# Attention output by eight matmuls a unit inside the up product, two down banks, and VectorE's result and residual at other steps

### What is the reference?

```python
x = x + _L0_xattn_ref(_layernorm(x), ctx_512, ctx_512, q_norm_w, k_norm_w, w_out)
x = x + _L0_ffn_ref(_layernorm(x), gate_w, up_w, down_w)

# attention: 16 heads of 32 channels, 4 key/value heads, rms norm, rotary angles
scores = jnp.einsum('bgnqd,bgkd->bgnqk', qg, k) * scale
attn = jax.nn.softmax(jnp.where(causal, scores, -1e30), axis=-1)
out = jnp.einsum('bgnqk,bgkd->bgnqd', attn, v)      # then out @ w_out.T

# feed-forward: every operand rounded to fp8 in blocks of 32 (_mx_dequant)
gate = _mx_linear(x2d, gate_w)                      # 512 -> 2048
up = _mx_linear(x2d, up_w)
h = jax.nn.silu(gate) * up
out = _mx_linear(h, down_w)                         # 2048 -> 512
```

### What was edited?

The two float16 parts of a unit's values now lie side by side (2 x 33 columns). A matmul with the high part of the probabilities takes both at once, one with the low part takes the high values only, and the two partial sums stand in different columns of the bank, which a new reduction on VectorE adds up. These eight matmuls are issued two at a time ahead of each k of the up product instead of twelve in a row behind it. The down product alternates between `bk_acc` and `bk_pt`, and VectorE takes its result one step later. The residual and its statistics move from a step with c % 4 == 2 to the end of the step before it, except in the setup. The low part of the values is made by GpSimd from values that ScalarE has scaled in place, where VectorE did both in one operation. SyncE issues the load of x and the context at the end of its step instead of near its start, and the store of the result one step later.

```diff
         qc = carve(NQK * HD).rearrange("p (h d) -> p h d", d=HD)
         qs = carve(NQK * HD).rearrange("p (h d) -> p h d", d=HD)
         parts = [carve16(NQK * 4 * HD).rearrange("p (h w d) -> p h w d", w=4, d=HD) for _ in range(2)]
-        vpart = [[carve16(136)[:, 0:NK * KD].rearrange("p (g d) -> p g d", d=KD) for _ in range(2)]
-                 for _ in range(2)]
+        vboth = [carve16(NK * 68).rearrange("p (g d) -> p g d", d=68) for _ in range(2)]
+        vpart = [(both[:, :, 0:KD], both[:, :, KD:2 * KD]) for both in vboth]
         qkt = [carve16((NR + 1) * P).rearrange("p (h t) -> p h t", t=P) for _ in range(2)]
         sm = [carve(NR * P).rearrange("p (h t) -> p h t", t=P) for _ in range(2)]
         nmax = [carve(NR) for _ in range(2)]
...
         t_banks = (bk_gate, bk_up, bk_pt)
         hmax_ps = bk_up[:, 0:NB]
         xmax_ps = bk_row[:, 0:NB]
-        o_ps = bk_qo[:, 352:352 + NR * 36].rearrange("p (h d) -> p h d", d=36)
+        o_ps = bk_qo[:, 0:NR * 68].rearrange("p (h d) -> p h d", d=68)
+        osum = bk_qo[:, 288:288 + NR * 34].rearrange("p (h d) -> p h d", d=34)[:, :, 0:KD]
+        accs = (bk_acc, bk_pt)
 
 
         consts_in = sem("consts_in")
...
-                # the load of x and the context: SyncE, behind the transposes of qkt
+                # the same, at the end of SyncE's step
                 if tile_live(-7):
                     ...
                     ge(sp, v_ready, b + kc + 7 - 4)
                     sp.dma_start(xt[par], x_rows[bass.ds(at, P), :]).then_inc(x_in[par], 16)
                     sp.dma_start(ct[par], ctx_rows[bass.ds(at, P), :]).then_inc(x_in[par], 16)
-                if c % 4 == 3 and ffn_live(b, c - 7):
+                if c % 4 == 0 and ffn_live(b, c - 8):
                     ...
                     sp.dma_start(out_rows[bass.ds(at, P), :], yout[m]).then_inc(y_out[m], 16)
...
                     last.then_inc(g_ready, 1)
                     ge(pe, hst, 2 * b + 2 * c)
-                    for k in range(KT):
-                        last = three(bk_up[:], rows[:, k, :], rows[:, KT + k, :], up_t[:, 0, k, cols],
-                                     up_t[:, 1, k, cols], k == 0, k == KT - 1)
-                    last.then_inc(u_ready, 1)
                 if unit(4):
                     if (kc - 4) % 4 == 0:
                         ge(pe, v_ready, b + kc - 4 + 4)
                     ge(pe, pt_in[(kc - 4) % 2], turned(b, kc - 4))
                     ge(pe, ao_ready, b + kc - 4)
-                    u, tile = (kc - 4) % 4, pt[(kc - 4) % 2]
-                    vh, vl = vpart[((kc - 4) // 4) % 2]
-                    for n in range(NR):
-                        last = three(o_ps[:, n, 0:KD], tile[:, n, :], tile[:, NR + n, :],
-                                     vh[:, u, :], vl[:, u, :], True, True)
-                    last.then_inc(o_ready, 1)
+                for k in range(KT):
+                    if unit(4):
+                        u, tile = (kc - 4) % 4, pt[(kc - 4) % 2]
+                        both = vboth[((kc - 4) // 4) % 2]
+                        pe.matmul(o_ps[:, k, 0:2 * KD], tile[:, k, :], both[:, u, 0:2 * KD],
+                                  start=k == 0, stop=False, skip_group_check=True)
+                        last = pe.matmul(o_ps[:, k, 0:KD], tile[:, NR + k, :], both[:, u, 0:KD],
+                                         start=False, stop=k == NR - 1, skip_group_check=True)
+                        if k == NR - 1:
+                            last.then_inc(o_ready, 1)
+                    if ffn_live(b, c):
+                        last = three(bk_up[:], rows[:, k, :], rows[:, KT + k, :], up_t[:, 0, k, cols],
+                                     up_t[:, 1, k, cols], k == 0, k == KT - 1)
+                        if k == KT - 1:
+                            last.then_inc(u_ready, 1)
                 if unit(1):
...
                 if ffn_live(b, c - 2):
                     j = (c - 2) % J
+                    acc = accs[((c - 2) // 4) % 2]
                     if j == 0:
-                        ge(pe, yout_ready, b + c - 2)
+                        ge(pe, yout_ready, b + c - 2 - 4)
                     ge(pe, hpart_in[c % 2], turned(b, c - 2))
                     tile = hpart[c % 2]
                     for n in range(KT):
-                        last = three(bk_acc[:], tile[:, n, :], tile[:, KT + n, :], down_t[:, 0, KT * j + n, :],
+                        last = three(acc[:], tile[:, n, :], tile[:, KT + n, :], down_t[:, 0, KT * j + n, :],
                                      down_t[:, 1, KT * j + n, :], j == 0 and n == 0, j == J - 1 and n == KT - 1)
...
                     ge(act, x_in[par], dma_count(b, kc) * 2)
                     ge(act, o_ready, b + kc - 4)
+                    nc.scalar.activation(ct[par], ct[par], ACT.Identity, scale=FV).then_inc(vs_ready, 4)
+                    ge(act, vs_ready, b + kc + 4)
                     nc.scalar.activation(vpart[par][0][:, :, 0:HD], ct[par].rearrange("p (g d) -> p g d", d=HD),
-                                         ACT.Identity, scale=FV).then_inc(vhi_ready, 4)
+                                         ACT.Copy).then_inc(vhi_ready, 4)
                 if tile_live(12):
...
                     nc.gpsimd.tensor_tensor(part[:, NH:NQK, 1, :], qc[:, NH:NQK, :], part[:, NH:NQK, 0, :],
                                             ALU.subtract).then_inc(qlo_ready, 4)
+                if tile_live(1):
+                    par = ((kc - 1) // 4) % 2
+                    ge(pool, vhi_ready, b + kc - 1 + 4)
+                    nc.gpsimd.tensor_tensor(vpart[par][1][:, :, 0:HD], ct[par].rearrange("p (g d) -> p g d", d=HD),
+                                            vpart[par][0][:, :, 0:HD], ALU.subtract).then_inc(v_ready, 4)
                 if tile_live(13):
...
                 def tile_live(p):
                     return (kc - p) % 4 == 0 and (live or 0 <= b + kc - p < STEPS)
+                early = not live and b + c < 0
+                def residual(p):
+                    xpar = ((kc - p) // 4) % 2
+                    ge(v, w_ready, b + kc - p + 4)
+                    ge(v, xr_in[xpar], dma_count(b, kc - p))
+                    ge(v, x1_out[xpar], dma_count(b, kc - p) - 16)
+                    v.scalar_tensor_tensor(x1[xpar], bk_row[:], FW, xr[xpar], ALU.mult, ALU.add
+                                           ).then_inc(x1_ready, 4)
+                def residual_stats(p):
+                    xpar = ((kc - p) // 4) % 2
+                    ge(v, x1_ready, b + kc - p + 4)
+                    ge(v, xn2_ready, b + kc - p)
+                    v.bn_stats(bst2[:, 0:6], x1[xpar]).then_inc(st2, 2)
+                    ge(v, st2, b + kc - p + 2)
+                    v.sem_inc(v_waited, 1)
+                    v.bn_aggr(mv2[:, 0:2], bst2[:, 0:6]).then_inc(st2, 2)
+                    ge(v, st2, b + kc - p + 4)
+                    ge(v, rstd2_ready, b + kc - p)
+                    v.tensor_scalar(arg2[:, 0:1], mv2[:, 1:2], EPS, None, ALU.add).then_inc(arg2_ready, 4)
                 if tile_live(8):
                     ge(v, aoh_ready, b + kc - 8 + 4)
                     v.tensor_tensor(aop[:, 1, :], ao[((kc - 8) // 4) % 2], aop[:, 0, :], ALU.subtract
                                     ).then_inc(aol_ready, 4)
-                if (c - 6) % 4 == 0 and ffn_live(b, c - 6):
-                    m = ((c - 6) // 4) % 2
-                    ge(v, x1f_in[m], dma_count(b, c - 6))
-                    ge(v, d_done, b + c - 6 + 4)
-                    ge(v, y_out[m], dma_count(b, c - 6) - 16)
-                    v.scalar_tensor_tensor(yout[m], bk_acc[:], FO, x1f[m], ALU.mult, ALU.add
+                if (c - 7) % 4 == 0 and ffn_live(b, c - 7):
+                    m = ((c - 7) // 4) % 2
+                    ge(v, x1f_in[m], dma_count(b, c - 7))
+                    ge(v, d_done, b + c - 7 + 4)
+                    ge(v, y_out[m], dma_count(b, c - 7) - 16)
+                    v.scalar_tensor_tensor(yout[m], accs[m][:], FO, x1f[m], ALU.mult, ALU.add
                                            ).then_inc(yout_ready, 4)
...
                     ge(v, z_ready, b + c)
                     v.scalar_tensor_tensor(y, bk_ht[:], SNAP_FLOOR, y, ALU.max, ALU.subtract).then_inc(q_ready, 1)
-                if tile_live(1):
-                    par = ((kc - 1) // 4) % 2
-                    ge(v, vhi_ready, b + kc - 1 + 4)
-                    v.scalar_tensor_tensor(vpart[par][1][:, :, 0:HD], ct[par].rearrange("p (g d) -> p g d", d=HD), FV,
-                                           vpart[par][0][:, :, 0:HD], ALU.mult, ALU.subtract).then_inc(v_ready, 4)
-                if tile_live(10):
-                    xpar = ((kc - 10) // 4) % 2
-                    ge(v, w_ready, b + kc - 10 + 4)
-                    ge(v, xr_in[xpar], dma_count(b, kc - 10))
-                    ge(v, x1_out[xpar], dma_count(b, kc - 10) - 16)
```

(52 more changed lines are left out.)

### What does the profiler show before the change?

How to read it: one execution, slowest core, us unless ns; L and a number is a source line. 1 busy time by engine, 2 the same in 40 slices (tenths; PEclk the granted TensorE clock), 3 DMA queues, 4 the chain that set the end, 5 groups by cost and what they waited for, 6 DMA issues and landing times.

```text
span 1356.2 us, 26045 instructions
## 1 busy us (share of the span) xinstructions
PE 1225.8 (90%) x7296; PEld 602.6 (44%) x7296; DVE 1111.4 (82%) x2203; ACT 757.2 (56%) x1585; POOL 1038.9 (77%) x966
## 2 busy tenths in 40 slices
PE   0454549999999999999999999999999999999997
PEld 0233324444444444444444444444444444444442
DVE  7999778888888888888888888888888888876553
ACT  1667774565665666555555555556556556543221
POOL 3878996887888888887888888888888878765552
PEclk9975769999999999999999999999999999999998
DMA  9845744667666566655566566655666666663222
GB/s 315 308 112 131 170 94 90 122 129 139 132 134 129 128 127 128 134 128 129 130 136 129 127 124 134 129 127 129 137 133 133 130 116 133 128 127 79 62 55 55
DMA packets 467286, 177.40 MB, mean 131 GB/s; under 512 B 431904, under 2 KB 436384, under 8 KB 466208
## 3 DMA queue, kind: packets, MB, share of 16 engines
q1 hardware_dynamic: 467232, 176.77, 58.9%
HBM read 55.05 MB, written 16.78 MB: 53 GB/s over the span
## 4 chain that ended last, share of the span: by engine, by line
PE 67%; DVE 11%; POOL 9%; issue 7%; ACT 3%; DMA 2%; POOLq 0%; DVEq 0%; ACTq 0%; SPq 0%
PE bk_acc L646 6%; PE bk_gate L646 6%; PE bk_up L648 6%; PE bk_up L646 6%; PE bk_gate L647 6%; PE bk_up L647 6%; PE bk_gate L648 6%; PE bk_acc L648 6%; PE bk_acc L647 6%; DVE area L1138 2%; PE bk_row L646 2%; PE bk_row L647 2%; PE bk_row L648 2%; PE bk_s L618 2%; POOL area L843 2%
## 5 line engine op out<-in xcount | busy, mean ns | idle before, releaser
L708 ACT ACTIVATE bk_ht<-area 128x512 f32<-128x512 f32 x128 | 77.0, 602 | 291.6 <-POOL area L858 291.6
L848 POOL TENSOR_TENSOR area<-area 128x512 f16<-128x512 f32 x128 | 148.1, 1157 | 100.1 <-ACT area L737 100.1
L843 POOL TENSOR_TENSOR area<-area 128x512 f32<-128x512 f32 x128 | 135.6, 1059 | 110.4 <-DVE area L999 110.3
L646 PE MATMUL bk_acc<-down_t,area 128*128 128x512 f16 x512 | 195.0, 381 | 6.7 <-DMA area<-area 6.7
L646 PE MATMUL bk_gate<-gate_t,area 128*128 128x512 f16 x512 | 194.6, 380 | 1.6 <-DMA area<-area 0.9
L647 PE MATMUL bk_acc<-down_t,area 128*128 128x512 f16 x512 | 194.8, 380 | 0.0
L648 PE MATMUL bk_acc<-down_t,area 128*128 128x512 f16 x512 | 194.8, 380 | 0.0
L647 PE MATMUL bk_gate<-gate_t,area 128*128 128x512 f16 x512 | 194.6, 380 | 0.0
L648 PE MATMUL bk_gate<-gate_t,area 128*128 128x512 f16 x512 | 194.5, 380 | 0.0
L646 PE MATMUL bk_up<-up_t,area 128*128 128x512 f16 x512 | 194.0, 379 | 0.0
L647 PE MATMUL bk_up<-up_t,area 128*128 128x512 f16 x512 | 194.0, 379 | 0.0
(11 more groups left out here) (187 smaller groups left out, 2759.1 us busy)
## 6 DMA issues: line engine op xcount, KB each, us to landing
area<-in_x_dram SPq DMA_DIRECT2D x64, 256.0 KB, 3.0
area<-area SPq DMA_TRANSPOSE x576, 3.1
x_scratch<-area SPq DMA_DIRECT2D x32, 256.0 KB, 2.2
area<-x_scratch SPq DMA_DIRECT2D x32, 256.0 KB, 3.0
out_dram<-area SPq DMA_DIRECT2D x32, 256.0 KB, 2.2
gate_t<-in_L_ffn_gate_w_dram SPq DMA_DIRECT2D x4, 1024.0 KB, 9.5
up_t<-in_L_ffn_up_w_dram SPq DMA_DIRECT2D x1, 4096.0 KB, 19.2
down_t<-in_L_ffn_down_w_dram SPq DMA_DIRECT2D x1, 4096.0 KB, 21.1
```

Source lines behind the costliest of these rows:

```text
L646: pe.matmul(dst, lhs_hi, rhs_hi, start=start, stop=False)
L843: nc.gpsimd.tensor_tensor(blocks(hd), blocks(yq[(c - 1) % 2]), spread(hm[(c - 1) % 2], NB), ALU.mult).then_inc(hd_ready, 1)
L848: nc.gpsimd.tensor_tensor(hdp[:, 1, :], hd, hdp[:, 0, :], ALU.subtract).then_inc(hlo_ready, 1)
```

### How fast was the old version?

| | value |
|---|---|
| device time, median of 3 executions | 1358.63 us (1354.26 to 1358.71) |
| the profiled execution's own time | 1357.95 us |
| its span | 1356.2 us |
| TensorE matmuls busy | 1225.8 us, 90% |
| TensorE weight loads busy | 602.6 us, 44% |
| VectorE busy | 1111.4 us, 82% |
| GpSimd busy | 1038.9 us, 77% |
| ScalarE busy | 757.2 us, 56% |
| TensorE's mean granted clock | 0.961 of full speed |
| chain that ended last | TensorE 67%, VectorE 11%, GpSimd 9%, issue 7% |

### Did it help?

Slower: a run takes 1.9% more time than it did.

The changed kernel takes 1382.87 us (median of 4, 1382.19 to 1383.32) against 1357.36 us before: a ratio of 1.0192, 95% interval 1.0176 to 1.0208. It is 25.5 us slower; 10 us faster was forecast.

The account below looks back on a forecast made before the run. After the setup TensorE, busy for all 400 us between 600 and 1000, was taken to set the end. Sum: 1358.6 - 11 (116 units' saving) + 1 (setup) = 1348.5 us, range 1342 to 1357.

Parts of the forecast that it names:

- TensorE sets the end, so only what shortens or stalls its stream counts: Steps after the setup: TensorE busy all 400 us from 600 to 1000, against VectorE 86% and GpSimd 81%.
- the 11 us of gain: Steps 0 to 115, where TensorE is the limit: 116 of 128 units each save 0.09 to 0.10 us.
- Eight matmuls instead of twelve save 0.09 to 0.10 us a unit: Attention-output matmuls: four of 66 columns (28 ns) and four of 33 (26 ns), 0.22 us in place of 0.31.
- the feared exposed weight load: Short matmuls woven among long ones each expose 0.10 us: +0.5 us for each of 116 units, about 1415 us; slower 0.08.
- The extra reduction costs about 1 us in the setup: Other 12 units, in the setup: VectorE's extra reduction, less the split handed to GpSimd and ScalarE, costs perhaps 1 us.
- The matmuls keep 0.7 us of slack in their earlier wait: Before the up product, matmuls wait earlier for VectorE's previous result; an extra reduction of perhaps 0.35 us leaves 0.7 us.
- The steps that lose the residual or the result gain some: Slack of the matmuls' wait for VectorE: steps losing the residual or VectorE's result gain some, no size given.
- The second bank removes a wait that costs nothing: Down product: the second down bank removes a wait that costs nothing today, so no term in the sum.

### Why was the prediction wrong?

**The main cause.** The change lengthened a loop through GpSimd, ScalarE and VectorE that was already nearly as long as TensorE's stream. A tile (four steps) needed 35.8 us of TensorE's stream, and the loop needs 35.67 us, measured with the eight woven matmuls and no new work on the loop. That is 0.10 to 0.15 us of room in a tile. Into this loop the change put two things. VectorE's result of the down product (0.74 us) now stands ahead of the rounding in the one step where GpSimd waits for that rounding: the time from GpSimd's product `hd`, with which it opens a step's feed-forward work, of step 2 to that of step 3 (c % 4) went from 8.39 us, or 8.51 us with two hold-ups by TensorE in the mean, to 9.05 us. GpSimd got the split of the values (0.43 us) in a stretch in which it waits only for ScalarE: from step 1 to 2, 10.45 became 10.76 us. Put into the kernel before with nothing else but the second bank and SyncE's order, the two made it 1380.3 us, 23.7 us more than before, where the whole change loses 25.5; the result without the split made it 1372.6 us. With the result alone put back, the changed kernel took 1372.4 instead of 1382.9 us. Of the 24.2 us between the two profiled executions, 17.3 lie in 88 steady steps, 6.1 ahead of them and 0.8 behind them.

**"TensorE sets the end, so only what shortens or stalls its stream counts."** This is the step that failed, and with it the 11 us of gain. It is true that TensorE was busy for all of 400 us. That says who was last, and nothing of how far behind the next loop was. The prediction took busy shares of 86% for VectorE and 81% for GpSimd as room; but work on a loop of dependent operations has no room in proportion to its engine's idle time. GpSimd was idle up to 2.1 us ahead of its products, waiting for VectorE, in steps where VectorE had next to no gap itself.

**"Eight matmuls instead of twelve save 0.09 to 0.10 us a unit."** Right in size: 0.22 instead of 0.31 us. The short matmuls follow one another after about 30 ns in the weave as well, so the feared exposed weight load, and 1415 us with it, did not come. The Trainium skill, TensorE: Matmul & The Clock Gate, Back-to-back issue gap, has an issue floor of about 25 ns for matmuls of 1 to 64 columns; the traces agree, with 26 ns for 33 columns. But the 11 us never reached the end. With the woven matmuls alone the kernel took 1362.0 us, a tile 35.80 us as before; with the reduction left out too, 35.67 us and 1355.5 us, the same as before within 0.1%. So of 0.33 us a tile saved, 0.15 at most could be had, and the new reduction of 0.43 us a step took that.

**"The extra reduction costs about 1 us in the setup."** It cost 3.2 us ahead of GpSimd's 13th product `hd` (331.0 us with it, 327.8 without), where the prediction had VectorE and GpSimd set the pace; this term was too small. Twelve units at 0.43 us are 5 us; the split's way to GpSimd was meant to pay most of that, but with it the start was 0.7 us longer (329.7 against 329.1 us, beside the moved result). The changed kernel's whole start is 6.1 us longer.

**"The matmuls keep 0.7 us of slack in their earlier wait."** This failed once a tile. With the woven matmuls alone TensorE lost 0.17 us a tile ahead of them, waiting for VectorE; without the reduction nothing. In the changed kernel it is 0.16 us a tile, but there the loop sets the pace and TensorE is 6% of the chain that ended last, so this is no cause of the loss.

**"The steps that lose the residual or the result gain some."** Step 2 lost the result's 0.74 us, but VectorE's rounding for that step was done 2.2 us before GpSimd took it up even with the result there (728.71 and 730.94 us in the kernel before), so nothing came of it; in step 3 GpSimd waits for the rounding, and there the result fell. The residual at the end of step 1 took VectorE's room there as well, as far as the runs single it out: with the split back on VectorE beside it, the time from step 2 to 3 was 10.17 us and the kernel took 1402.2 us, where the same split beside the moved result, but without the moved residual, leaves 9.05 us.

**"The second bank removes a wait that costs nothing."** Nothing contradicts it, but its own price, SyncE's order and the moved residual by itself were not tried. The result's 15.6 us over the kernel before contain the first two, and 12.2 of them lie in the 88 steady steps. The last 2.6 us, between 1380.3 and 1382.9, came with the woven matmuls, their reduction and the residual; in the traces these two kernels differ by 0.6 us in the 88 steps and by 3.5 us ahead of them, where the reduction alone cost 3.2 us. How they divide was not tried.

**How the profile could have told.** The Trainium skill, Perfetto Trace Analysis, Identifying the Most-Contended Engine, says that TensorE's matmul busy share is no good measure of how close it is to its limit. The traces agree: in the changed kernel the share stays high, with TensorE busy for 395.5 of 400 us, 98.9%, while a tile takes 36.6 us for 35.5 us of stream, 97%. The wait list hides most of it, as the modelled end of a matmul lies 0.17 us behind the start of the next. The distance of the loop was to be read in the trace of the kernel before. GpSimd has stretches of 8.03 and 10.39 us with no gap but its waits for ScalarE. And from 633 to 741 us the gate products of one step start every 35.76 us, the operation of VectorE that frees their bank every 35.66 us: the others ran ahead of TensorE by 0.10 us a tile, until VectorE once in ten tiles waited 1.00 us for TensorE.

### What carries over to other kernels?

When one engine is busy throughout, measure the runner-up before crediting a saving: cut the trace at one operation of the next busiest engine, follow what each stretch waits for, and take the sum as the floor. Where the runner-up drifts ahead of the busy engine, as by 0.10 us in 35.76 here, the drift is the room. Work moved between steps or engines is priced by where it lands on that loop and not by the busy share of the engine: 0.74 us of VectorE was free in one step and cost 0.66 us in the next. And moves that were made together have to be judged together: the split on GpSimd cost 7.7 us where the residual stood as before, and undoing it cost 19 us where the residual had been moved into its room.

### What did the runs show of the hardware?

One VectorE operation on 128x512, the low part of the normed input, took from 0.69 to 1.69 us, and how long it took goes by where it starts behind one of GpSimd's operations of 1.16 us:

| kernel | starts behind GpSimd's start | takes | ends behind GpSimd's start |
|---|---|---|---|
| before, with the eight woven matmuls and their reduction | 1.02 us | 0.69 us | 1.71 us |
| changed | 0.54 us | 1.16 us | 1.70 us |
| changed, with the split back on VectorE | 0.25 us | 1.46 us | 1.71 us |
| before, once, at 625.86 us | 0.01 us | 1.69 us | 1.70 us |

It ends at the same distance each time, as if it took 0.69 us and could begin only when GpSimd's operation was nearly done. GpSimd's next operation, which starts while VectorE's runs, is stretched in turn: L863, 1.16 us in two steps of the tile, took 1.61 us beside it, and 1.74 us in a third step. The Trainium skill, SBUF — State Buffer, SBUF: two separate sides, says that a VectorE operation with two SBUF inputs and a GpSimd operation that reads SBUF share a pair of ports, which the one that starts first holds for its whole instruction. L1084, L859 and L863 of the changed kernel all read two tiles of SBUF, and the times agree with such a lock; no run here changed the inputs to test it. The rows of the first three kernels of the table, pair by pair, with GpSimd's next operation in the changed kernel:

```profile
701.39 1.16 POOL L854 TENSOR_TENSOR area<-area 128x512 f16<-128x512 f32 x1 [0.82 <-ACT area L743]
702.41 0.69 DVE L1071 SCALAR_TENSOR_TENSOR area<-area 128x512 f16<-128x512 f32 x1
...
711.83 1.16 POOL L859 TENSOR_TENSOR area<-area 128x512 f16<-128x512 f32 x1 [0.82 <-ACT area L746]
712.37 1.16 DVE L1084 SCALAR_TENSOR_TENSOR area<-area 128x512 f16<-128x512 f32 x1 [0.61 <-ACT area L750]
712.94 1.61 POOL L863 TENSOR_TENSOR area<-area 128x512 f16<-128x512 f32 x1
...
723.95 1.16 POOL L861 TENSOR_TENSOR area<-area 128x512 f16<-128x512 f32 x1
724.20 1.46 DVE L1082 SCALAR_TENSOR_TENSOR area<-area 128x512 f16<-128x512 f32 x1
```
